# An attention and expert block on 8 cores: which queue loads the second half of x and stores the second tile

## The chip, the cores and the metric

The kernel runs on the 8 cores of one Trainium2 chip, one program on all of them, each with its own tokens. The metric is the device time of the slowest core, in microseconds; lower is better.

## What is computed

`x` is (2, 1024, 128). It is normalised over its last axis. One branch is causal attention with 16 heads of 8 numbers each, the other a router that picks 2 of 8 experts for each token, a gated unit in each expert, and a sum weighted by the router. The result is `x + attention * silu(experts)`.

```python
xn = layernorm(x)
q, k, v = split(xn @ in_proj_w.T + in_proj_b)      # 16 heads of 8
s = softmax(causal(q k^T * 8**-0.5)) v @ out_proj_w.T + out_proj_b
combine = top-2 of softmax(xn @ Wr), made to sum to 1
ffn = sum_e combine[:, e] * ((relu(xn @ Wg[e]) * (xn @ Wu[e])) @ Wd[e])
out = x + s * silu(ffn)
```

## The kernel before, in words

Four cores share a batch. Each takes every fourth token as its own (256 tokens, the output's columns, in two tiles of 128), but reads all 1024 tokens of its batch, since it needs all keys and values. x comes as 8 blocks of 128 tokens (128 partitions x 128 numbers), and lies in DRAM as two halves of four blocks each, `x[0]` and `x[1]`, 256 KB each, 2 KB for each partition.

Every engine has its own list of instructions, written out in its own block, and engines meet only at semaphores. A DMA is issued from the list of an engine too, and its wait stands ahead of it in that list.

SP (lines 365 to 405) issues every transfer of the kernel. First the two halves of x, each with a semaphore of its own (`x_loaded[0]`, `x_loaded[1]`), then `front` (the weights and biases of q and k), `more` (weights of v, masks, router), and the four parts of the experts' gate and up weights. Then it waits for the split terms of k and q, and moves them into `rows` pair by pair, with the experts' down weights between (lines 381 to 399), loads `end` (output weights, the own x, a bias), and stores the output: for each tile it waits for `o_ready[t]`, issues, and at last waits until both stores have landed (lines 402 to 405).

DVE (line 534 on) waits for `x_loaded[0]`, takes `bn_stats` of blocks 0 to 3 (L554), waits for `x_loaded[1]`, takes those of blocks 4 to 7, then `bn_aggr` of all eight (L557). With ACT's Ln and Exp (L462, L464) and four small operations (L560 to L566) this gives each token's mean and scale. Nothing is normalised before all eight blocks have their statistics. DVE then writes xn of blocks 0, 1, 2, 4, 5 (L571), ACT of blocks 3, 6, 7 (L467). PE transposes them (L813), DVE and ACT copy the transposed halves (L575, L471), and PE projects q and k (L820, L821). k and q are then cut into three bfloat16 terms by ACT, DVE and POOL (L476 to L490, L581 to L593, L435), and the router begins (L612, L615, and its exponential on ACT, L493).

PE runs 72 small matmuls on an identity matrix from its start (L804, `keep_warm`), so as to be busy while x is loaded. POOL clears buffers meanwhile, the longest of them `v_all` (L425, L428).

From there on all engines follow one list, `ORDER`, sorted by a table of times written by hand (`AT`, `LAG`): score units `a` for the maxima and `b` for the weights, exponentials, products with v (`pv`), the experts' `up` and `down`. After the list come the last turn and division of the context, its transposition (L1029), ACT's copies of it (L531), the output projection (L1034), DVE's `gated` (L796), and the sum with x: tile 0 of `o_t` by POOL (L451), tile 1 by DVE (L798).

ACT (line 453 on) begins with a load of its function table (L458) and an Ln on a small tile `warm` (L460), and ends with the two copies of L531.

Of the kernel before, what the change touches and what calls it, by code (L numbers as in the profile page):

```python
# [24 lines left out]
P = 128  # L25
# [5 lines left out]
BLOCKS = S // P  # L31
TOK = BLOCKS * OWN
TILES = TOK // P
# [141 lines left out]
def build(nc, x, front, more, w_gate_up, w_down, end, out):  # L175
    ctx = ExitStack()
    with ctx:
        def sb(name, shape, dt=F32):
            return ctx.enter_context(nc.sbuf_tensor(name, shape, dt))

        def sem(name):
            return ctx.enter_context(nc.semaphore(name))
# [3 lines left out]
        x_sb = sb("x_sb", [P, BLOCKS, E])  # L186
# [61 lines left out]
        o_t = sb("o_t", [P, TOK])  # L248


        x_loaded = [sem(f"x_loaded{i}") for i in range(2)]
# [75 lines left out]
        o_ready = [sem(f"o_ready{t}") for t in range(TILES)]  # L327
        stored = sem("stored")
# [3 lines left out]
        HB = BLOCKS // 2  # L332
# [31 lines left out]

        @block.sync
        def _(sp):
            for i in range(2):
                sp.dma_start(x_sb[:, i * HB:(i + 1) * HB, :], x[i]).then_inc(x_loaded[i], 16)
            sp.dma_start(front_sb[:, :], front).then_inc(front_loaded, 16)
            sp.dma_start(more_sb[:, :], more).then_inc(more_loaded, 16)  # L370
            for i in range(EXPERTS // 2):
                sp.dma_start(w_gu[:, 2 * i:2 * i + 2, :, :], w_gate_up[i]).then_inc(gu_loaded[i], 16)

            def load_down(i):
                sp.dma_start(w_d[:, i * 4:(i + 1) * 4, :, :], w_down[i]).then_inc(down_loaded[i], 16)

            def spread(pair, columns, loaded):
                dims = slice(pair * 2 * D, (pair + 1) * 2 * D)
                sp.dma_start(rows[:, pair, columns], terms[dims, :, columns]).then_inc(loaded, 16)

            sp.wait_ge(terms_set, 1)
            sp.wait_ge(k_low, 1)
            sp.wait_ge(k_again, 1)
            sp.wait_ge(k_copied, 1)
            for pair in range(G // 2):
                spread(pair, slice(0, CH), k0_loaded)
            sp.wait_ge(q_low, 1)
            for pair in range(G // 2):
                spread(pair, slice(S, S + TOK), q_loaded)
            sp.wait_ge(k_low, 2)  # L390
            sp.wait_ge(k_again, 2)
            sp.wait_ge(k_copied, 2)
            for pair in range(G // 2):
                spread(pair, slice(CH, S), k1_loaded)
            for g in range(1, GROUPS):
                for pair in range(g * G // 2, (g + 1) * G // 2):
                    spread(pair, slice(0, S + TOK), qk_loaded[g - 1])
                if g < 3:
                    load_down(g - 1)
            sp.dma_start(end_sb[:, :], end).then_inc(end_loaded, 16)  # L400

            for t in range(TILES):
                sp.wait_ge(o_ready[t], 1)
                sp.dma_start(out[:, t * P:(t + 1) * P], o_t[:, t * P:(t + 1) * P]).then_inc(stored, 16)
            sp.wait_ge(stored, 16 * TILES)

        @block.gpsimd
# [46 lines left out]
        def _(act):  # L454
            def chunk(c):
                return slice(c * CH, (c + 1) * CH)

            nc.scalar.preload_act_table_set("natural_log_exp_and_others")  # L458
            act.wait_ge(warm_ready, 1)
            nc.scalar.activation(warm[:, 1:2], warm[:, 0:1], ACT.Ln)  # L460
# [68 lines left out]
            for t in range(TILES):  # L529
                act.wait_ge(context_turned, t + 1)  # L530
                nc.scalar.activation(context_t[:, t * P:(t + 1) * P], ps[:, CONTEXT_BANKS[t], 0:P], ACT.Copy)\  # L531
                  .then_inc(context_t_ready, 1)

        @block.vector
        def _(dve):
# [553 lines left out]
```

## Time and profile before

| | us |
|---|---|
| median of three runs | 72.0 |
| lowest, highest | 71.59, 72.22 |
| the profiled execution's own time | 71.79 |
| its span, first to last instruction, slowest core | 70.0 |
| spans of the eight cores | 69.3 to 70.0 |
| busy in the span: PE, DVE, ACT, POOL | 62.1, 49.2, 40.0, 32.7 |

The span is what the trace shows; 1.8 us of the execution's own time lie around it. Times in the rows are microseconds from the start of a core's span. Busy times of PE come from matmuls whose ends are modelled, so that 89% busy does not mean 89% of its peak. A row's "idle before" and the releaser behind it say for what an engine stood still. The mean share of the DMA engines is high in the first half of the span and near nothing after 38 us, but for the last slice, where the stores are.

### The profile page before, as it was taken

What the parts mean: (1) busy time and instruction counts of PE and PEld (TensorE: products, weight loads), DVE (VectorE), ACT (ScalarE), POOL (GpSimd) and SP (SyncE); (2) the same over time, 40 slices, a digit from 0 to 9 for tenths busy, and PEclk for the clock granted to TensorE, in tenths of its full rate; (3) what the DMA queues carried; (4) which work ended last, traced back from release to release, by engine and by line L of the source; (5) the groups of instructions that cost most, each with busy time, mean ns of one, the idle gap of its engine ahead of it and who ended that gap; (6) DMA issues with size and microseconds to landing.
All of it is one profiled execution on the core that took longest, in us unless ns stands there. A gap on an engine that the chain in (4) does not pass through costs nothing.

```text
span 70.0 us, 2686 instructions; the slowest of 8 cores (69.3 to 70.0 us)
## 1 busy us (share of the span) xinstructions
PE 62.1 (89%) x1140; PEld 44.4 (63%) x1140; DVE 49.2 (70%) x139; ACT 40.0 (57%) x79; POOL 32.7 (47%) x53
## 2 busy tenths in 40 slices
PE   0999079999799999999999999999999999999810
PEld 0999065896667547586558658575785755867500
DVE  1058781898958999996496799998999600696450
ACT  5201574962973633858973395977024799794300
POOL 5999702560796660089994999393000000000020
PEclk9999999999999999999999999999999999999997
DMA  0998999206789998999983000000000000000002
GB/s 1 233 215 261 314 309 325 77 0 122 143 153 101 168 193 243 214 205 232 170 194 91 9 0 0 9 5 9 0 9 0 0 9 0 9 0 9 0 1 74
DMA packets 3612, 7.19 MB, mean 103 GB/s; under 512 B 400, under 2 KB 1680, under 8 KB 3600
## 3 DMA queue, kind: packets, MB, share of 16 engines
q1 hardware_dynamic: 3600, 7.02, 43.0%
q8 instruction: 9, 0.15, 0.9%
q14 instruction: 3, 0.02, 0.2%
HBM read 4.27 MB, written 0.13 MB: 63 GB/s over the span
## 4 chain that ended last, share of the span: by engine, by line
PE 62%; DVE 20%; DMA 6%; ACT 5%; issue 2%; SPq 1%; ACTq 0%
PE ps L847 13%; PE ps L980 12%; PE ps L883 11%; PE ps L917 8%; DVE mx L736 7%; PE ps L952 7%; DMA x_sb<-x 6%; PE ps L923 2%; DVE k_rest L581 2%; DVE terms L587 2%; PE ps L868 2%; ACT terms L481 2%; PE ps L821 2%; PE ps L934 1%; PE ps L963 1%
## 5 line engine op out<-in xcount | busy, mean ns | idle before, releaser
L736 DVE TENSOR_REDUCE mx<-ps 128x2 f32<-128x1024 f32 (+1 forms) x20 | 24.0, 1220 | 3.2 <-PE ps L923 2.2
L518 ACT ACTIVATE probs<-ps 128x1024 f32<-128x1024 f32 (+2 forms) x20 | 17.8, 938 | 8.4 <-PE ps L963 8.2
L847 PE MATMUL ps<-xn_t,w_gu 128*128 128x256 f32 x64 | 16.0, 388 | 0.4 <-ACT up_sb L511 0.4
L441 POOL TENSOR_TENSOR hid<-gate,up_sb 128x256 f32<-128x256 f32 x16 | 11.3, 725 | 5.4 <-ACT up_sb L511 5.1
L448 POOL TENSOR_TENSOR hid<-hid,wide_combine 128x256 f32<-128x256 f32 x16 | 11.1, 728 | 4.7 <-ACT wide_combine L502 4.7
L847 PEld LDWEIGHTS ps<-xn_t,w_gu 128*128 128x128 f32 x64 | 11.4, 190 | 2.9 <-ACT up_sb L511 0.8
L980 PE MATMUL ps<-probs,v_all 128*18 128x256 f32 (+7 forms) x256 | 10.0, 288 | 0.0
L451 POOL TENSOR_TENSOR o_t<-gated,x_bias 128x128 f32<-128x128 f32 x1 | 0.5, 452 | 19.1 <-DVE gated L796 19.1
L510 ACT ACTIVATE gate<-ps 128x256 f32<-128x256 f32 x16 | 6.1, 383 | 5.4 <-PE ps L847 5.3
L917 PE MATMUL ps<-rows 64*64 64x512 bf16 (+1 forms) x96 | 8.2, 354 | 0.2
L804 PE MATMUL ps<-ident_h 128*128 128x128 bf16 x84 | 6.5, 248 | 1.8 <-POOL ident_h L413 1.7
L883 PE MATMUL ps<-hid,w_d 128*32 128x256 f32 (+1 forms) x80 | 7.8, 382 | 0.0
L980 PEld LDWEIGHTS ps<-probs,v_all 128*18 128x18 f32 x256 | 5.6, 97 | 2.8 <-ACT probs L518 1.0
L804 PEld LDWEIGHTS ps<-ident_h 128*128 128x128 bf16 x84 | 6.1, 114 | 2.0 <-POOL ident_h L413 1.7
L952 PE MATMUL ps<-rows 64*64 64x256 bf16 (+7 forms) x256 | 6.8, 227 | 0.0
L952 PEld LDWEIGHTS ps<-rows 64*64 64x64 bf16 x256 | 4.6, 107 | 2.6 <-DVE mx L736 1.1
L883 PEld LDWEIGHTS ps<-hid,w_d 128*32 128x32 f32 (+1 forms) x80 | 4.8, 126 | 2.1 <-issue 0.7
L511 ACT ACTIVATE up_sb<-ps 128x256 f32<-128x256 f32 x16 | 6.1, 383 | 0.0
L917 PEld LDWEIGHTS ps<-rows 64*64 64x64 bf16 x96 | 2.7, 105 | 3.8 <-issue 2.0
L963 PE MATMUL ps<-ident_h,masks_h 64*64 64x64 bf16 x128 | 4.4, 191 | 0.0
L923 PE MATMUL ps<-masks_h,ident_h 64*64 64x256 bf16 x64 | 4.2, 269 | 0.0
L554 DVE BATCH_NORM_STATS2 bn<-x_sb 128x6 f32<-128x128 f32 x8 | 1.7, 280 | 3.1 <-DMA x_sb<-x 3.1
(117 smaller groups left out, 74.8 us busy)
## 6 DMA issues: line engine op xcount, KB each, us to landing
w_gu<-w_gate_up SPq DMA_DIRECT2D x4, 512.0 KB, 8.3
rows<-terms SPq DMA_DIRECT2D x6, 320.0 KB, 6.9
w_d<-w_down SPq DMA_DIRECT2D x2, 512.0 KB, 8.8
x_sb<-x SPq DMA_DIRECT2D x2, 256.0 KB, 3.5
rows<-terms SPq DMA_DIRECT2D x4, 128.0 KB, 3.1
more_sb<-more SPq DMA_DIRECT2D x1, 260.0 KB, 5.1
end_sb<-end SPq DMA_DIRECT2D x1, 192.5 KB, 7.0
front_sb<-front SPq DMA_DIRECT2D x1, 129.0 KB, 3.7
```

Source lines behind the costliest of these rows:

```text
L441: nc.gpsimd.tensor_tensor(hid[:, s // FC, s % FC, :], gate[:, s % GATES, :], up_sb[:, s % GATES, :], ALU.mult).then_inc(hid_ready, 1)
L448: nc.gpsimd.tensor_tensor(hid[:, e, f, :], hid[:, e, f, :], wide_combine[:, e, :], ALU.mult)\
L510: nc.scalar.activation(gate[:, s % GATES, :], ps[:, UP_BANKS[s], 0:TOK], ACT.Relu)
L511: nc.scalar.activation(up_sb[:, s % GATES, :], ps[:, UP_BANKS[s], TOK:2 * TOK], ACT.Copy)\
L518: nc.scalar.activation(probs[:, n % PROBS, :, 0:B_COLS[u]], ps[:, pair:pair + 2, 0:B_COLS[u]], ACT.Exp, scale=SCALE).then_inc(exp_done, 1)
L736: nc.vector.tensor_reduce(found, scores, X, ALU.max).then_inc(a_used, 1)
L804: nc.tensor.matmul(ps[:, WARM_BANK, 0:P], ident_h[:, :], ident_h[:, :], start=True, stop=True)
L847: last = nc.tensor.matmul(ps[:, UP_BANKS[s], i * TOK:(i + 1) * TOK], w_gu[:, e, i, c * P:(c + 1) * P], own_t, start=True, stop=True)
L883: last = nc.tensor.matmul(turn_bank[at, :], w_d[:, e, f, at], hid[:, e, f, :], start=(e == experts[0] and f == 0), stop=(e == experts[-1] ...
L917: last = nc.tensor.matmul(ps[c * HALF:(c + 1) * HALF, PAIR_OF[what] + r, at:at + keys], rows[pair_rows(r), g * G // 2 + c, own], rows[pair ...
L952: nc.tensor.matmul(ps[side * HALF:(side + 1) * HALF, pair + r, at:at + w], of[:, keys:keys + HALF], of[:, S + kb * OWN:], start=(i == 0 an ...
L980: last = nc.tensor.matmul(ps[h * SLOT:h * SLOT + VW, PV_BANK, kb * OWN:TOK], v_all[:, kb, g * G + h, 0:VW], probs[:, n % PROBS, h % 2, at: ...
```

## The change

ACT's queue takes over two of SP's transfers: the load of the second half of x, which becomes ACT's first instruction, ahead of its table load, and the store of the output's second tile, which becomes its last. SP keeps everything else in its order, and still waits at the end for both stores. Semaphores and their waits on DVE are the same.

```diff
         def _(sp):
-            for i in range(2):
-                sp.dma_start(x_sb[:, i * HB:(i + 1) * HB, :], x[i]).then_inc(x_loaded[i], 16)
+            sp.dma_start(x_sb[:, 0:HB, :], x[0]).then_inc(x_loaded[0], 16)
             sp.dma_start(front_sb[:, :], front).then_inc(front_loaded, 16)
...
             sp.dma_start(end_sb[:, :], end).then_inc(end_loaded, 16)
 
-            for t in range(TILES):
-                sp.wait_ge(o_ready[t], 1)
-                sp.dma_start(out[:, t * P:(t + 1) * P], o_t[:, t * P:(t + 1) * P]).then_inc(stored, 16)
+            sp.wait_ge(o_ready[0], 1)
+            sp.dma_start(out[:, 0:P], o_t[:, 0:P]).then_inc(stored, 16)
             sp.wait_ge(stored, 16 * TILES)
...
         def _(act):
+            nc.scalar.dma_start(x_sb[:, HB:BLOCKS, :], x[1]).then_inc(x_loaded[1], 16)
             nc.scalar.preload_act_table_set("natural_log_exp_and_others")
             act.wait_ge(warm_ready, 1)
...
                 nc.scalar.activation(context_t[:, t * P:(t + 1) * P], ps[:, CONTEXT_BANKS[t], 0:P], ACT.Copy)\
                   .then_inc(context_t_ready, 1)
+            act.wait_ge(o_ready[1], 1)
+            nc.scalar.dma_start(out[:, P:TOK], o_t[:, P:TOK]).then_inc(stored, 16)
```

The start of SP's list before, where x is loaded (`x_sb` is x in SBUF, `front_sb` and `more_sb` weights of attention, `w_gu` those of the experts):

```order
0 L365 UNCONDITIONAL_BRANCH
1 L368 DMA x_sb<-x 128x512 x2
2 L369 DMA front_sb<-front 128x258
3 L370 DMA more_sb<-more 128x520
4 L372 DMA w_gu<-w_gate_up 128x1024 x4
```

and now:

```order
0 L365 UNCONDITIONAL_BRANCH
1 L367 DMA x_sb<-x 128x512
2 L368 DMA front_sb<-front 128x258
3 L369 DMA more_sb<-more 128x520
4 L371 DMA w_gu<-w_gate_up 128x1024 x4
```

One of the two issues of x is gone from SP, and everything behind it stands one place earlier.

The start of ACT's list before (the table load, the Ln of `warm`, the scale of each token in `stat`, its part of xn):

```order
0 L453 UNCONDITIONAL_BRANCH
1 L458 ACT_TABLE_LOAD
2 L460 ACTIVATE warm<-warm 128x1
3 L462 ACTIVATE stat<-mv,warm 128x8
4 L464 ACTIVATE stat<-stat 128x8
5 L467 ACTIVATE xn<-x_sb,stat 128x128 x3
```

and now:

```order
0 L451 UNCONDITIONAL_BRANCH
1 L456 DMA x_sb<-x 128x512
2 L457 ACT_TABLE_LOAD
3 L459 ACTIVATE warm<-warm 128x1
4 L461 ACTIVATE stat<-mv,warm 128x8
5 L463 ACTIVATE stat<-stat 128x8
6 L466 ACTIVATE xn<-x_sb,stat 128x128 x3
```

The issue of x's second half stands ahead of ACT's table load and of all its activations.

The end of ACT's list before, behind the last exponentials:

```order
72 L518 ACTIVATE probs<-ps 128x2x448
73 L525 ACTIVATE raw<-ps 128x128 x2
74 L531 ACTIVATE context_t<-ps 128x128 x2
75 L177 UNCONDITIONAL_BRANCH
```

and now:

```order
73 L517 ACTIVATE probs<-ps 128x2x448
74 L524 ACTIVATE raw<-ps 128x128 x2
75 L530 ACTIVATE context_t<-ps 128x128 x2
76 L533 DMA out<-o_t 128x128
77 L177 UNCONDITIONAL_BRANCH
```

The store of tile 1 follows ACT's last copy, with nothing behind it.

## Rows read from the trace of the kernel before

**Rows 1.** The cores: span and mean granted TensorE clock of each.

```profile
core 0: 70.0 us, clock 0.995
...
core 3: 69.9 us, clock 0.991
...
core 7: 69.3 us, clock 0.997
```

**Rows 2.** The chain that ended last, core 0: start, us, what.

```profile
1.17 4.03 DMA x_sb<-x
...
10.30 1.11 PE ps L821 x2
...
17.96 2.86 PE ps L847 x12
```

**Rows 3.** Timeline, DVE and ACT, of cores 0, 3 and 7 in turn: start, us, instruction.

```profile
5.22 0.87 DVE L554 BATCH_NORM_STATS2 bn<-x_sb 128x6 f32<-128x128 f32 x4 [0.63 <-DMA x_sb<-x]
6.13 0.64 DVE L557 BATCH_NORM_AGGREGATE mv<-bn 128x2 f32<-128x6 f32 x8
17.14 0.19 ACT L493 ACTIVATE ps<-rt 128x16 f32<-128x16 f32 x1 [1.25 <-DVE rt L615]
...
3.95 1.85 DVE L554 BATCH_NORM_STATS2 bn<-x_sb 128x6 f32<-128x128 f32 x8 [2.74 <-DMA x_sb<-x]
5.84 0.64 DVE L557 BATCH_NORM_AGGREGATE mv<-bn 128x2 f32<-128x6 f32 x8
16.85 0.19 ACT L493 ACTIVATE ps<-rt 128x16 f32<-128x16 f32 x1 [1.25 <-DVE rt L615]
...
3.73 1.65 DVE L554 BATCH_NORM_STATS2 bn<-x_sb 128x6 f32<-128x128 f32 x8 [2.52 <-DMA x_sb<-x]
5.42 0.64 DVE L557 BATCH_NORM_AGGREGATE mv<-bn 128x2 f32<-128x6 f32 x8
16.64 0.19 ACT L493 ACTIVATE ps<-rt 128x16 f32<-128x16 f32 x1 [1.25 <-DVE rt L615]
```

**Rows 4.** The tile x_sb, core 0: issue durations in ns, issue to landing.

```profile
L368 SPq DMA_DIRECT2D x_sb<-x x2: 373/396/420, 0.7 to 1.2; - x2
...
DMA to landing us min/median/max: 3.0/3.5/4.0
```

**Rows 5.** Timeline of core 0, ACT's first instructions.

```profile
0.74 1.28 ACT L458 ACT_TABLE_LOAD   x1 [0.74 <-PEq L1078]
...
6.80 0.30 ACT L462 ACTIVATE stat<-mv,warm 128x8 f32<-128x8 f32 x1 [4.57 <-DVE mv L557]
```

**Rows 6.** Windows: busy us of PE, PEld, DVE, ACT, POOL, clock, DMA, GB/s; last row core 2.

```profile
1.75:2.50 0.75, 0.75 (x9) 0.75 (x10) 0.00 (x0) 0.48 (x2) 0.75 (x4) 1.00 0.93 199
2.00:4.00 2.00, 2.00 (x22) 2.00 (x21) 0.28 (x2) 0.23 (x2) 1.92 (x6) 1.00 0.92 262
4.50:5.50 1.00, 1.00 (x22) 1.00 (x20) 0.37 (x3) 0.00 (x0) 1.00 (x1) 1.00 0.36 75
...
2.50:3.50 1.00, 1.00 (x12) 1.00 (x11) 0.00 (x0) 0.00 (x0) 0.92 (x3) 1.00 1.06 383
```

**Rows 7.** The end on core 0: timeline, the tile o_t, one window.

```profile
66.91 0.45 POOL L451 TENSOR_TENSOR o_t<-gated,x_bias 128x128 f32<-128x128 f32 x1 [19.05 <-DVE gated L796]
67.17 0.34 DVE L798 TENSOR_TENSOR o_t<-gated,x_bias 128x128 f32<-128x128 f32 x1
67.39 0.83 SPq L404 DMA_DIRECT2D out<-o_t  x2
...
DMA to landing us min/median/max: 1.6/1.7/1.8
...
68.50:68.75 0.25, 0.00 (x0) 0.00 (x0) 0.00 (x0) 0.00 (x0) 0.00 (x0) 1.00 0.14 37
```

**Rows 8.** Core 0, PE: a window (matmuls behind x), and the idle stretch.

```profile
5.00:7.00 2.00, 2.00 (x39) 1.97 (x36) 1.51 (x12) 0.20 (x1) 2.00 (x1) 1.00 0.77 232
...
9.07 0.30 PE L813 MATMUL ps<-ident,xn 128*128 128x128 f32 x1 [1.93 <-DVE xn L571]
```

## The prediction

> **What bounds the kernel now.** I read the cores first [rows 1]: all eight stand between 69.3 and 70.0 us, and the metric is the slowest, core 0. Then its chain of waits in order of time [rows 2]. The reader is to see two things. The chain begins with a transfer, x_sb<-x from 1.17 to 5.20 us, and everything up to the first gate activations is one dependent line through DVE, ACT and PE: statistics, normalising, turning, projections, the split of k. From 17.96 us on it is nearly all TensorE work laid end to end. So whatever the prologue loses or gains is carried to the end, as no other supply comes late enough to hide it. The chain ends with DVE's last operation, its half of o_t, and behind it stand the stores.
>
> The change touches only the two ends. In the middle SP's list is the same, and SP's next issue after w_gu waits for the k terms, not for an earlier issue.
>
> **How far the start is carried.** [rows 3] gives DVE's and ACT's rows on three cores. On core 0 bn_stats (L554) is in two groups of four, with 0.63 us idle between them; the second starts at 5.22 and ends at 5.22 + 0.87 = 6.09, bn_aggr starts at 6.13, and the router's exponential (L493) at 17.14. On core 3 the eight run back to back from 3.95 for 1.85 us, aggregation at 5.84, L493 at 16.85. On core 7 they run 1.65 us from 3.73, aggregation at 5.42, L493 at 16.64. From core 3 to core 0 the shift is 0.29 at both places: one to one. From core 7 to core 3 it is 0.42 at the first and only 0.21 at the second. On core 7 something else holds the line for the missing 0.21 us once the statistics are that early; which work it is matters less than where it begins. So the prologue has a floor: aggregation earlier than about 5.42 + 0.21 = 5.63 brings nothing, later costs one to one. Core 0 stands 0.50 above that floor, and the spans of [rows 1] repeat this order.
>
> **The load of x, part by part.** Before, SP issues the two halves (256 KB each) one behind the other, from 0.74 and about 1.17 us, and then front, more and w_gu. An issue takes 0.37 to 0.42 us; the halves land 3.0 and 4.0 us after their issue [rows 2, 4], so at about 3.7 and at 5.20 on core 0. After, ACT's first instruction is the issue of the second half. ACT's list starts at 0.74 us [rows 5], as SP's does, so that issue moves forward by 0.43 us (1.17 to 0.74), and front, more and w_gu behind it on SP by one issue too.
>
> ACT pays one issue, some 0.40 us, ahead of its table load: the load then ends at 0.74 + 1.28 + 0.40 = 2.42 us, and ACT, after one small Ln, has nothing to do until 6.80 (4.57 us idle [rows 5]). Cost nothing; the cover is ten times the price.
>
> What does the half itself gain? The transfers, not the issues, fill the time. The windows [rows 6] show it: in 1.75 to 2.50 us core 0 moved 199 GB/s at a DMA share of 0.93, in 2.00 to 4.00 us 262 GB/s at 0.92; core 2 moved 383 GB/s in one microsecond of the same stretch. What the earlier issue can use is the room in the first stretch: (383 - 199) x 0.75 us = 138 KB, at 383 GB/s 0.36 us. The bounds for the arrival of all 512 KB are 0 (engines as busy as they look by the share of 0.93) and 0.43 us (all of the issue's advance). I take 0.36, from 5.20 to 4.84 us.
>
> The important point is that both halves are now in flight at once. Before, the first half was served ahead of the second, and DVE did four of its eight bn_stats (until 5.22 - 0.63 = 4.59) while the second half was still coming. With two queues fed at the same moment I expect each engine to alternate between them, so that the first half is complete only about when the second is: the overlap is gone. Then core 0: both halves at 4.84, eight bn_stats back to back 4.86 + 1.65 = 6.51, aggregation at 6.53 in place of 6.13: +0.40 us, above the floor, so it all counts. Core 7, whose halves needed no overlap to run back to back, starts later as well but has 0.21 us of floor.
>
> The Trainium skill, "DMA: Bandwidth & Descriptors", section "Issuing engines are not separate DMA queues", says the same against this change: transfers started by different engines run on the same 16 DMA engines and interleave, and only the issue time on the sequencer is saved. By this case's numbers that rule gives at most the 0.43 us of issue, and the interleaving is what I price above; the trace of before has all its loads on one queue and cannot show it.
>
> **The store, part by part.** Core 0 [rows 7]: POOL's half of o_t is ready at 66.91 + 0.45 = 67.36, DVE's at 67.17 + 0.34 = 67.51. SP issues both stores from 67.39 in 0.83 us; with some 0.42 us for one, the second begins at about 67.82, although its data was ready at 67.51. It lands 1.8 us after its issue (the first 1.6), near 69.6, and the span ends at 70.0. Between 68.50 and 68.75 us the engines moved 37 GB/s at a share of 0.14 [rows 7]: a gap between the bursts of the two stores, so there is room. After, ACT, whose last copy is long done, issues the second at 67.51 + 0.02 = 67.53: 0.29 us earlier. The bounds: a gain of 0.29, and 0 if ACT starts its issue late or if stores side by side take as long as one behind the other. I take 0.29, for that gap. SP still waits for both; nothing is queued behind ACT's new wait but the end of its program.
>
> **The sum.** +0.40 - 0.29 = +0.11 us on the profiled execution: 71.79 to 71.90 us. The median of the runs shown, 72.0, stands 0.2 above the profiled run; I predict 72.1 us on that scale. About 1% (0.72 us) is what a measurement of this kernel can tell from no change.
>
> **Rivals.**
> (B) *The order is kept*: the first half is still served first, only the second comes earlier. For it: SP's and ACT's issues start together, and a half is only 128 pieces of 2 KB, so a DMA engine may finish its pieces of one before it turns to the other. Against: nothing makes the first half the one that wins on all 16 engines, and DVE waits for all 16. Price: the second half lands at 5.20 - 0.36 = 4.84 (4.77 with the whole 0.43), so that core 0 gains 0.36 to 0.43 us; core 3, whose halves already run back to back, keeps its 69.9 and gains 0.2 at most down to the floor. The slowest core gains 0.1 to 0.4, with the store 0.4 to 0.7 us: 71.3 to 71.6, likeliest 71.5.
> (C) *Interleaved, and no advance*: slower than before. Both halves complete at core 0's 5.20, eight bn_stats end at 6.87, +0.77; with -0.29 for the store 72.5, and 72.8 if the store gives nothing. For it: the engines' share is already 0.92 to 0.93, and front and more, now 0.43 us earlier on SP's queue, press on the second half; in 4.50 to 5.50 us core 0 moved only 75 GB/s [rows 6], a stall that catches whatever is still in flight. Against: the room in the first stretch. It decides from a landing of both halves later than 4.71 us: there aggregation comes 0.29 us late, as much as the store gives back.
> (D) *The clock*: PE idles 1.93 us on core 0, between its warm-up matmuls and 9.07 [rows 8], and the granted clock in those windows is 1.00, the higher level (2.4 GHz). With +0.40 the idle stretch is 2.3 us. If that lost the clock, the matmuls at the start would run at the pace seen before it rose, 22 in 2.0 us [rows 6] where later 39 ran [rows 8]; L821's 1.11 us on the chain [rows 2] would grow by 0.77 of itself, and the transposes ahead of it (L813) likewise, together about +1.4 us: 73.5. Against it: core 0 already idles 1.93 us with no loss.
> (E) *The store does not do what it says*, with the start as in the forecast: 72.4.
>
> **Chances.** Forecast 0.40 (its own range 71.8 to 72.4), B 0.30, C 0.20, D 0.04, E 0.06. Faster by over 1% (under 71.3) needs B with its whole advance on every core, which I give just under half of B's mass, 0.14. Slower by over 1% (over 72.7): a third of C, D and a little of E, 0.13. Within 1%: 0.73. The range for 8 in 10 takes B's likelier half and C: 71.3 to 72.7.
>
> **What would show it.** Right: DVE's first bn_stats starts after 4.3 us on most cores and its eight run back to back; bn_aggr on the slowest core at 6.3 to 6.7; L493 moved by the same amount; the two stores issued by different queues within 0.2 us, and the last landing 1.8 us after DVE's o_t ends (before 2.1). Wrong: the first bn_stats still at 3.7 (B), bn_aggr after 6.8 (C), a granted clock under 1.00 between 7 and 12 us (D), ACT's store issued later than 0.1 us after o_t (E), or a change between 18 and 66 us, where I expect none.

## The result, and the profile after

The changed kernel takes 74.11 us (median of 5 runs, 73.97 to 75.12), the kernel before 71.9 in runs taken beside them (71.59 to 72.22): 1.0324 times as long, with an interval of 1.0288 to 1.036. The forecast was 72.1 us, with a range up to 72.7; the time lies outside it. The profiled execution took 73.97 us, its span 72.2. One thing is needed to read some numbers below: in part of the executions, of the kernel before too, the granted clock is 0.81 over most of the span on two or more cores, and they take some 78 us; but for one ratio below, which says so, the ratios leave these out.

The cores after, span and mean granted TensorE clock:

```profile
core 0: 69.7 us, clock 1.000
core 1: 72.0 us, clock 0.964
core 2: 71.2 us, clock 1.000
core 3: 69.6 us, clock 0.995
core 4: 71.6 us, clock 0.976
core 5: 69.4 us, clock 0.994
core 6: 72.2 us, clock 0.976
core 7: 69.4 us, clock 1.000
```

Before, all stood within 0.7 us [rows 1]. Now four (0, 3, 5 and 7, at 69.4 to 69.7) are as early as ever, and four are late by up to 2.8 us. So this is no added piece of work, which all would show, but an arrival that differs by core, and a second thing on the cores whose mean clock fell. The chain of core 6, the slowest (start, us, what), to be held against [rows 2]:

```profile
0.74 5.14 DMA x_sb<-x
...
12.18 1.81 PE ps L822 x2
```

The chain still begins with x, but its transfer takes 5.14 us. The two projections L822 take 1.81 us, before (L821) 1.11. The timeline of the same core (start, us, instruction, count, idle time before it), which answers to [rows 3, 5, 8]; SPq and ACTq are issues of DMAs:

```profile
0.74 0.37 SPq L367 DMA_DIRECT2D x_sb<-x  x1
0.74 0.40 ACTq L456 DMA_DIRECT2D x_sb<-x  x1
1.17 1.28 ACT L457 ACT_TABLE_LOAD   x1 [1.17 <-PEq L1079]
...
5.90 1.65 DVE L555 BATCH_NORM_STATS2 bn<-x_sb 128x6 f32<-128x128 f32 x8 [4.69 <-DMA x_sb<-x]
7.58 0.64 DVE L558 BATCH_NORM_AGGREGATE mv<-bn 128x2 f32<-128x6 f32 x8
10.52 1.65 PE L814 MATMUL ps<-ident,xn 128*128 128x128 f32 x8 [1.94 <-DVE xn L572]
19.72 0.19 ACT L492 ACTIVATE ps<-rt 128x16 f32<-128x16 f32 x1 [1.25 <-DVE rt L616]
...
69.77 0.34 DVE L799 TENSOR_TENSOR o_t<-gated,x_bias 128x128 f32<-128x128 f32 x1
...
70.14 0.36 ACTq L533 DMA_DIRECT2D out<-o_t  x1
```

Three places are to be seen. Both issues of x start at 0.74 and the table load ends 0.43 us later than before, as forecast. The eight bn_stats run back to back, but from 5.90. From aggregation to the router's exponential there are 12.14 us, where before there were 11.01 on core 0. Core 2 tells the two losses apart, since it aggregates at the same 7.58 and keeps its clock:

```profile
7.58 0.64 DVE L558 BATCH_NORM_AGGREGATE mv<-bn 128x2 f32<-128x6 f32 x8
10.52 1.09 PE L814 MATMUL ps<-ident,xn 128*128 128x128 f32 x8 [2.39 <-DVE xn L572]
18.59 0.19 ACT L492 ACTIVATE ps<-rt 128x16 f32<-128x16 f32 x1 [1.25 <-DVE rt L616]
```

It needs 11.01 us to its exponential, and the transposes take 1.09 us, against 1.65 on core 6 at a granted clock of 0.50, the lower level (1.2 GHz). Core 6 in windows (us of PE, PEld, DVE, ACT, POOL, granted clock, DMA share, GB/s):

```profile
1.75:2.50 0.75, 0.75 (x9) 0.75 (x10) 0.00 (x0) 0.74 (x2) 0.75 (x4) 1.00 0.21 55
2.50:3.25 0.75, 0.75 (x10) 0.75 (x9) 0.00 (x0) 0.17 (x1) 0.67 (x3) 1.00 0.98 311
3.25:4.25 1.00, 1.00 (x12) 1.00 (x11) 0.00 (x0) 0.00 (x0) 1.00 (x2) 1.00 1.31 283
4.25:5.25 1.00, 1.00 (x12) 1.00 (x10) 0.00 (x0) 0.00 (x0) 1.00 (x2) 1.00 0.66 96
...
10.84:14.24 3.40, 3.40 (x11) 2.12 (x10) 1.10 (x4) 0.99 (x4) 0.40 (x1) 0.50 0.65 230
```

By 4.25 us this core had moved 0.75 x 55 + 0.75 x 311 + 283 = 557 KB, more than the 524 KB (2 x 256 KiB) that x is, and yet x was not complete. The sizes of the packets tell what came: those of x have 2048 bytes, those of front 1032, those of more 2080. Core 6's DMA from 0 to 4.25 us, and then, from 0 to 2.15 us, that of cores 6 and 7:

```profile
DMA packets 322, 0.56 MB, mean 131 GB/s; under 512 B 28, under 2 KB 72, under 8 KB 322
...
DMA packets 0, 0.00 MB, mean 0 GB/s; under 512 B 0, under 2 KB 0, under 8 KB 0
...
DMA packets 21, 0.04 MB, mean 20 GB/s; under 512 B 0, under 2 KB 0, under 8 KB 21
```

Of the 322 packets, 246 are x's (504 KB), 44 those of `front` and 4 those of `more` (53 KB together), and 28 the small writes of semaphores. At 4.25 us, 16 of x's 256 packets had not ended, and then came a microsecond of 96 GB/s, the stall of [rows 6]: two of the 16 took 1.22 and 1.61 us, where the median of x's packets is 0.08. The other late cores are alike, with 27, 20 and 50 packets of x open at 4.25 (cores 1, 2 and 4). On the early ones there are 0, 5, 0 and 0, and in the kernel before at most 3 on any core. The other loads had moved only 12 and 21 KB on cores 1 and 4 by then, so their bytes do not account for the delay. The records fit this reading, which no run isolates: x's last pieces are still in flight when the stall comes.

The account of core 6 against core 0 before [rows 3, 7]: aggregation 6.13 to 7.58, +1.45; from there to the exponential 11.01 to 12.14, +1.13; the 50 us from there to DVE's o_t, nothing (50.37 and 50.39); from the end of o_t to the end of the span 2.49 to 2.09, -0.40. The sum is 2.18, and the spans are 70.0 and 72.2.

The cores' rows show one thing more. Of each two neighbours (0 and 1, 2 and 3, 4 and 5, 6 and 7) one is late and one is not. So it is in all five executions: in their 20 pairs the spans differ by 1.3 to 4.1 us, in the profiled execution of the kernel before by at most 0.6. The late one is the one whose first packet of x starts later: at 2.31 us against 1.76 (cores 1 and 0), 1.82 against 1.72 (2 and 3), 2.27 against 1.72 (4 and 5), 2.19 against 1.74 (6 and 7). The profiled executions of the four kernels below that load x like the changed one (the load alone, ACT's issue behind its table load, 96 and 112 warm-ups) repeat this in all their 16 pairs. A later start alone is not enough, since core 3 of the kernel before starts at 2.30 us too and has x by 4.9. That neighbours compete for their loads is thus likely, but no kernel here was run on one core of each pair alone.

### The profile page after: what moved, and what is told of

Read it like the earlier page. It is cut to its first block, busy times and chain, and to the rows that moved or that the text cites. A ratio compares the mean times of both kernels' runs of the same rounds, so it can differ in the third digit from the quotient of the medians.

```text
span 72.2 us, 2686 instructions; the slowest of 8 cores (69.4 to 72.2 us)
## 1 busy us (share of the span) xinstructions
PE 65.0 (90%) x1140; PEld 46.8 (65%) x1140; DVE 49.1 (68%) x139; ACT 40.0 (55%) x79; POOL 32.8 (45%) x53
## 4 chain that ended last, share of the span: by engine, by line
PE 63%; DVE 19%; DMA 7%; ACT 5%; issue 2%; ACTq 0%
PE ps L848 13%; PE ps L981 12%; PE ps L884 10%; PE ps L918 8%; DMA x_sb<-x 7%; DVE mx L737 7%; PE ps L953 7%; PE ps L822 3%; DVE bn L555 2%; PE ps L814 2%; PE ps L924 2%; DVE k_rest L582 2%; DVE terms L588 2%; PE ps L869 2%; ACT terms L480 2%
## 5 line engine op out<-in xcount | busy, mean ns | idle before, releaser
L805 PE MATMUL ps<-ident_h 128*128 128x128 bf16 x84 | 7.9, 280 | 1.7 <-POOL ident_h L411 1.7
L805 PEld LDWEIGHTS ps<-ident_h 128*128 128x128 bf16 x84 | 7.5, 133 | 2.0 <-POOL ident_h L411 1.7
```

What stands on the lines that cost most here:

```text
L805: nc.tensor.matmul(ps[:, WARM_BANK, 0:P], ident_h[:, :], ident_h[:, :], start=True, stop=True)
```

## The experiments

The theory at this point: x is late on some cores because the second half no longer stands ahead of front, more and the gate weights but beside them. Rivals: x is late because two queues share the DMA engines at all; ACT's issue itself is late or slow; the clock alone is the loss. The first four kernels divide the change.

**The store alone.** From the kernel before, only the second store to ACT's queue:

```diff
-            for t in range(TILES):
-                sp.wait_ge(o_ready[t], 1)
-                sp.dma_start(out[:, t * P:(t + 1) * P], ...
+            sp.wait_ge(o_ready[0], 1)
+            sp.dma_start(out[:, 0:P], ...
...
+            act.wait_ge(o_ready[1], 1)
+            nc.scalar.dma_start(out[:, P:TOK], ...
```

> x is loaded as before, only the second store goes by ACT's queue. Theory T (the loss is at the load of x: its last pieces land late beside front and more, and the longer idle of TensorE costs its clock): 71.6 us, 0.3 below the kernel before's 71.9, since the changed kernel's last landing came 1.5 us after ACT's issue and the store's 0.29 us are real. Rival S (the ACT-issued store or the second queue costs time at the end): 72.5 to 74.

The one run with the clock kept took 71.82 us, beside 71.92 for the kernel before: no verdict on 0.3 us from one pair. More runs of the same kernel, on another chip:

> e1 once more, beside e16 and for an interval, since e1's chip lowered clocks in both kernels. Theory T: the load of x is as in the kernel before, the store saves 0.2 to 0.3 us: 0.996 of the kernel before (71.6 us against 71.9), last landing 1.75 us after DVE's half of o_t in place of 2.1. Rival S (nothing or a loss at the store): 1.000 or above.

71.47 us (12 runs) against 71.78, a ratio of 0.9959, interval 0.993 to 0.9988. It is the only version here whose interval lies below the kernel before. Its end on core 0, timeline, where before SP issued both stores in 0.83 us [rows 7]:

```profile
67.20 0.33 DVE L799 TENSOR_TENSOR o_t<-gated,x_bias 128x128 f32<-128x128 f32 x1
...
67.56 0.37 ACTq L533 DMA_DIRECT2D out<-o_t  x1
```

The second issue stands 0.03 us behind the end of DVE's o_t (67.53), not 0.29, and both stores land in 1.6 us.

**The load alone.** From the kernel before, only x[1] to ACT's queue, ahead of the table load; both stores by SP.

> Only the second half of x goes by ACT's queue, both stores by SP's. Theory T: 74.4 us (the changed kernel's 74.1 plus the 0.29 of the store), four or so cores with aggregation (L558) after 7.0 us and some granted clocks near 0.97. Rival S: 72 or below.

74.5 us (74.09 to 75.59), where the one execution of the kernel before with its clock kept took 71.92 on this chip: the whole loss is here. Cores 1, 2, 4 and 7 aggregate between 7.21 and 8.57. Core 1, timeline, and its transfers of x:

```profile
6.90 1.64 DVE L554 BATCH_NORM_STATS2 bn<-x_sb 128x6 f32<-128x128 f32 x8 [5.68 <-DMA x_sb<-x]
8.57 0.64 DVE L557 BATCH_NORM_AGGREGATE mv<-bn 128x2 f32<-128x6 f32 x8
19.59 0.19 ACT L493 ACTIVATE ps<-rt 128x16 f32<-128x16 f32 x1 [1.25 <-DVE rt L615]
...
DMA to landing us min/median/max: 6.1/6.2/6.3
```

In the profiled execution no core lost the clock, against the expectation, although PE stood idle 3.36 us on this one; its exponential stands at aggregation + 11.02. In the other three executions one to three cores have a mean clock of 0.94 to 0.977. An arrival late enough costs the two microseconds without any clock.

**The companions held back.** The changed kernel, with SP waiting for both halves before it issues front:

```diff
             sp.dma_start(x_sb[:, 0:HB, :], x[0]).then_inc(x_loaded[0], 16)
+            sp.wait_ge(x_loaded[0], 16)
+            sp.wait_ge(x_loaded[1], 16)
             sp.dma_start(front_sb[:, :], front).then_inc(front_loaded, 16)
```

> The changed kernel, but SP waits until both halves of x have landed before it issues front, more and w_gu. Theory T: with nothing beside them both halves land at 4.0 to 4.5 us on every core (they moved 320 to 360 GB/s until 3.75 us), aggregation near 6.0 to 6.2, no clock lost, 71.6 us. Rival Q (a half issued by ACT lands late by itself: its first piece started 0.5 us after SP's): both halves still at 5.5 to 6 us on some cores, 74 us. If instead the later front and more become what the projections wait for, L822 starts behind front's landing.

Its total (78.41) is not comparable, since four cores ran at 0.81 from about 15 us on. The start was over by then. Core 0, timeline and a window:

```profile
3.87 1.65 DVE L557 BATCH_NORM_STATS2 bn<-x_sb 128x6 f32<-128x128 f32 x8 [2.65 <-DMA x_sb<-x]
...
3.25:4.25 1.00, 1.00 (x12) 1.00 (x11) 0.39 (x2) 0.00 (x0) 1.00 (x2) 1.00 0.22 82
```

The engines are nearly idle after 3.25, since nothing stands beside x, and it lands at 4.08 to 4.74 on seven cores, and at 5.18 on core 1. The two halves still come together, so the interleaving costs DVE's overlap and no more. Three of the four cores at full clock span 69.1, 69.2 and 70.1. The fourth, core 7, spans 71.1: more now landed at 13.07, so that holding everything back has a price of its own. Over all five executions 18 cores kept their clock, and 16 of them span 70.4 or less, where in the changed kernel 18 of 40 span over 71. That the companions make x late is shown; how they do it is not, as their few KB on cores 1 and 4 say.

To see whether front alone suffices, the same waits one line lower, between front and more:

> The changed kernel, but SP waits for both halves of x between front and more, so that front (129 KB in rows of 1032 bytes) is the only transfer beside x. Theory T asks which companion makes the late pieces: if front alone is enough, some cores have x after 5.4 us and the time is 73 or more; if it takes more and w_gu (the bytes behind it), x lands by 4.9 on all cores as it did with all three held (4.1 to 5.2), and the time is 71.6 to 72 unless more comes too late for the router.

73.17 us (72.58 to 73.86). bn_stats start at 4.31 to 5.04 on seven cores and at 5.71 on core 6: between the two cases. So front takes a part, and more and the gate weights the rest, as far as four executions at slightly lowered clocks can tell.

**The second queue without splitting x.** From the kernel before, x[0], x[1], more and the rest stay on SP; only the issue of front goes to ACT, as its first instruction. If the alternation of queues is what hurts, this should hurt too, though both halves are still in order.

> The kernel before, both halves of x and both stores by SP, but front issued by ACT's queue as its first instruction. It tells a second queue beside x from a split x. Theory T (what shares the engines with x makes it late): the pieces of x give way to front's 129 KB and the halves land 0.2 to 0.5 us later than before, with late pieces on some cores, 72.2 to 73. If only the split of x between two queues does harm: 71.9 or below.

74.35 us, ratio 1.0278 (1.0241 to 1.0316), nearly the whole loss with a load of 129 KB. Core 6, timeline and a window:

```profile
4.00 0.87 DVE L554 BATCH_NORM_STATS2 bn<-x_sb 128x6 f32<-128x128 f32 x4 [2.79 <-DMA x_sb<-x]
6.62 0.87 DVE L554 BATCH_NORM_STATS2 bn<-x_sb 128x6 f32<-128x128 f32 x4 [1.74 <-DMA x_sb<-x]
...
19.42 0.19 ACT L493 ACTIVATE ps<-rt 128x16 f32<-128x16 f32 x1 [1.26 <-DVE rt L615]
...
4.25:5.25 1.00, 1.00 (x14) 1.00 (x13) 0.62 (x4) 0.00 (x0) 1.00 (x2) 1.00 0.24 39
```

The first half is about in its old place, the second 1.4 us later than in [rows 3]. At the 328 GB/s that this core moves from 3.25 to 4.25 us, 129 KB take only 0.4 us. The rest is the stall again: 12 packets of x were still open at 4.25, one of them took 1.91 us, and the next microsecond moved 39 GB/s. Cores 1, 4 and 6 show a clock of 0.50 here too. What matters is what stands beside x, not who issues x.

**ACT's issue behind its table load.** Two lines of the changed kernel swapped, to see if the table load and the issue disturb each other:

> The changed kernel, but ACT issues the second half of x behind its table load, near 2.0 in place of 0.75 us. Theory T: the first half, now alone with nothing beside it at its start, lands at 3.3 to 3.9 us again and DVE takes four bn_stats early; the second half shares the engines with front and more for its whole length and lands at 5.5 us or later on every core, so aggregation is at 6.5 or later on every core, 73 to 75 us. If interleaving with the first half were the whole cause, the second half would land by 5.2 and the time would be 72.

The premise fell. Core 0, timeline:

```profile
0.74 1.28 ACT L456 ACT_TABLE_LOAD   x1 [0.74 <-PEq L1079]
0.78 0.37 ACTq L457 DMA_DIRECT2D x_sb<-x  x1
```

The issue does not wait for the table load, so this was the changed kernel over again: 74.46 us, ratio 1.0293 (1.0224 to 1.0363), two cores (aggregation at 7.58 and 8.14) with the clock lost. It tells nothing apart, but shows the loss a second time.

**ACT's issue late.** To restore the order (first half first, and its overlap), the issue was put behind the Ln of `warm` and a wait for POOL's early `parts_set`, at 2.50 us:

```diff
-            nc.scalar.dma_start(x_sb[:, HB:BLOCKS, :], x[1]).then_inc(x_loaded[1], 16)
...
             nc.scalar.activation(warm[:, 1:2], warm[:, 0:1], ACT.Ln)
+            act.wait_ge(parts_set, 2)
+            nc.scalar.dma_start(x_sb[:, HB:BLOCKS, :], x[1]).then_inc(x_loaded[1], 16)
```

> The changed kernel, but ACT's issue of the second half waits until POOL has cleared combine_parts, near 2.5 us, 1.7 us later (behind the table load alone it had still been issued at 0.78 us). Theory T: the first half lands at 3.2 to 3.9 us on most cores, as in the kernel before, and DVE takes its four bn_stats early; the second half then shares the engines with front, more and w_gu and lands at 5.5 us or later on most cores, aggregation at 6.4 or later, 73 to 75 us. Rival I (the interleaving of the two halves is what makes the late pieces): the second half has landed by 5.3 and the time is 72 to 72.5.

85.15 us, far above the 73 to 75 expected, ratio 1.1864 (1.1769 to 1.1959). This is the ratio that holds lowered clocks: in each of the four executions at least four cores have a mean clock of 0.82 to 0.84. Core 0, timeline, transfers of x, and two windows:

```profile
2.50 0.40 ACTq L460 DMA_DIRECT2D x_sb<-x  x1
...
10.11 0.87 DVE L556 BATCH_NORM_STATS2 bn<-x_sb 128x6 f32<-128x128 f32 x4 [5.39 <-DMA x_sb<-x]
...
DMA to landing us min/median/max: 3.1/5.3/7.6
...
6.00:10.00 4.00, 1.62 (x30) 1.45 (x26) 0.00 (x0) 0.00 (x0) 2.25 (x3) 1.00 0.89 289
12.20:19.00 6.80, 5.05 (x13) 3.41 (x14) 3.49 (x13) 3.17 (x8) 0.86 (x2) 0.50 0.22 87
```

The second half takes 7.6 us from its issue, while the engines move 289 GB/s, under a quarter of it x. Its first packet starts at 5.73 us, 3.2 us behind the issue. A queue that joins late, beside one already filled, is served far worse than by halves. All eight cores ran at 0.50 for most of 12.2 to 19 us. The four cores that kept 1.00 later on span 76.0 to 76.7.

**The clock.** Three kernels change only the number of PE's warm-up matmuls (`WARMING`, 72). The changed kernel with 96:

> The changed kernel with 96 in place of 72 warm-up matmuls. If the clock was lost for the longer idle stretch of TensorE (theory T's second part), no core shows a clock below 1.00 between 7 and 18 us and the slowest is at 71.2 to 71.5 us of span like core 2 of the changed kernel (late x, clock kept): 73.1 us. If the clock had another cause: 74.1.

74.26 us (73.28 to 75.08), not the 73.1 expected. Late cores aggregate at 7.11 to 7.88; one of them (core 1, idle 2.10) still lost the clock and spans 72.4, the others did not and span up to 71.3. Fewer losses, not none: over all executions 5 of 32 cores have a mean clock under 0.98, in the changed kernel 15 of 40. With 112, so that PE is busy nearly until xn comes:

> The changed kernel with 112 warm-up matmuls, which end 2 us later than 72 do (near 9.6 us where the clock rises early). Theory C: no core shows the lower clock between 7 and 18 us, also those with aggregation after 7 us, and each core's L492 is at aggregation + 11.0 or at the end of the warm-up plus 8.1; 72.5 to 73.3 us. Rival: the late cores still lose their clock as one did with 96, and the time is 74.

Core 3, timeline and a window:

```profile
8.12 0.64 DVE L558 BATCH_NORM_AGGREGATE mv<-bn 128x2 f32<-128x6 f32 x8
11.06 1.09 PE L814 MATMUL ps<-ident,xn 128*128 128x128 f32 x8 [1.32 <-DVE xn L572]
19.14 0.19 ACT L492 ACTIVATE ps<-rt 128x16 f32<-128x16 f32 x1 [1.25 <-DVE rt L616]
...
10.00:18.00 8.00, 6.80 (x40) 5.44 (x41) 5.87 (x16) 5.87 (x11) 2.62 (x3) 1.00 0.37 120
```

No core is under 1.00 between 7 and 18 us, and the exponential stands at aggregation + 11.02 even after the latest arrival of this run. The total, 73.85 us (ratio 1.0293, 1.0199 to 1.0387), is above what was expected: on the three cores where x is earliest the longer warm-up itself now holds the line (exponential at 18.66 to 18.84, floor 16.6). The opposite, the kernel before with 40, where x comes early and only PE's idle time grows:

> The kernel before with 40 in place of 72 warm-up matmuls, so that TensorE stands idle some 2 to 4 us ahead of its transposes although x is as early as before. Theory C (TensorE's idle stretch costs the clock, late x only lengthens it): several cores show 1.2 GHz (0.5) somewhere between 7 and 18 us, and their exponential L493 comes 0.7 to 1.1 us later than aggregation + 11.0; 72.8 to 73.5 us. Rival: the clock falls only where x is late (aggregation after 7 us), so none falls here, and the time is 71.9 to 72.4.

73.49 us, ratio 1.0242 (1.0142 to 1.0342). Core 6, timeline and a window:

```profile
5.29 0.64 DVE L557 BATCH_NORM_AGGREGATE mv<-bn 128x2 f32<-128x6 f32 x8
8.55 1.06 PE L813 MATMUL ps<-ident,xn 128*128 128x128 f32 x8 [2.44 <-DVE xn L571]
17.41 0.19 ACT L493 ACTIVATE ps<-rt 128x16 f32<-128x16 f32 x1 [1.25 <-DVE rt L615]
...
10.10:13.40 3.30, 3.30 (x6) 1.65 (x5) 0.93 (x2) 1.60 (x3) 1.35 (x2) 0.50 0.86 305
```

Aggregation is as early as before (5.40 on this core), and the exponential comes 12.1 us behind it, on all cores 11.9 to 12.5. Idle time of PE ahead of the first real matmuls costs 0.8 us here (17.41 against the floor of 16.64) and up to 1.5 on other cores (core 1: 5.81 + 11.01 = 16.82, measured 18.33), with x on time. The clock's records of cores 0, 4 and 5 stand at 1.00 throughout, but their transposes (L813) take 1.94 us, as they do on core 1 at a recorded 0.50, and 1.09 in the kernel before: they ran at the lower clock too, and the record missed it.

**Holding the companions in the kernel before.** If alternation is the harm, x alone on SP's queue, with the store by ACT, might beat everything. SP waits for x_loaded[0] before front:

> Both halves of x by SP, one behind the other, only the second store by ACT, and SP waits for the landing of x's first half before it issues front, more and w_gu. Theory T (x's last pieces are late because front and more run beside them): the first half lands by 3.9, the second by 4.6 us on all cores, aggregation (L558) at or below 5.7 us, which is the floor, every undisturbed core at 69.0 to 69.3 us of span, 71.3 us in all against 71.9 before. Rival Q (the lateness of some pieces is the memory's at that hour, whatever is in the queues): the second half still lands at 4.9 to 5.2 us on two or more cores, and the time is 71.6. Rival M (front and more come too late when held): L822 or the cast of masks start behind their landing and the time is above 71.9.

73.14 us against 72.35, ratio 1.0108 (1.0073 to 1.0143), on a chip that put cores of both kernels at 0.81 for some 7 us from 17 us on, this one for longer. The start did what was hoped: x complete by 4.35 on seven cores (5.29 on core 5), the exponential at its floor, 16.64, on seven, and the cores at full clock span 69.1 to 69.3, core 5 69.7. On another chip:

> e5 once more, since its chip lowered the clock (0.81) behind 17 us on most cores in both kernels. Theory T: on cores with full clock the span is 69.0 to 69.3 us wherever the second half landed before 4.5, and the time 71.2 to 71.6 against 71.9 to 72.0 before. Rival H (starting all cores at once, at the floor, itself brings the lower clock behind 17 us): the kernel before keeps its clock on this chip and this one does not, with spans of 70 to 71.5 on cores whose x was early.

One run took 71.77 us, five about 77.8, with the clock at 0.81 from 14 us on; the kernel before had 71.55 to 72.01 and four of seven such runs. Last, holding them until both halves are in, beside those further runs of the store alone:

> Both halves of x by SP, the second store by ACT, and SP waits for both halves before front, more and w_gu: nothing is beside x at all. Theory T: the halves land by 3.9 and 4.5 us on every core (with front released at 3.7 by e5 and e15, three of 16 cores still had the second half at 5.16 to 5.29), aggregation at or below 5.6, undisturbed cores at 69.1 to 69.3 us, 71.2 us in all, 0.990 of the kernel before. Rival Q (some late pieces come without any companion): a core still has x after 5 us and the time is 71.6. Rival M (more comes too late): on some core L493's successor comes later than aggregation + 11.0, as on core 7 of e3 (more at 13.1 us), and the time is 72 or more.

One run took 71.58 us, five 77.7 to 78.0 at a clock of 0.85, where on the same chip none of 12 runs of the store alone and none of 17 of the kernel before took over 73.6. So the earlier x shows no gain: the exponential is at its floor on seven cores, yet 71.58, from one execution, is not below the 71.47 of the store alone, and the low clock comes more often. Core 3 in that run, timeline:

```profile
3.52 0.87 DVE L557 BATCH_NORM_STATS2 bn<-x_sb 128x6 f32<-128x128 f32 x4 [2.30 <-DMA x_sb<-x]
5.31 0.87 DVE L557 BATCH_NORM_STATS2 bn<-x_sb 128x6 f32<-128x128 f32 x4 [0.92 <-DMA x_sb<-x]
5.37 0.33 SPq L371 DMA_DIRECT2D front_sb<-front  x1
```

Nothing stood beside x there, and the second half still came at 5.3. Fourteen packets of x that started between 2.79 and 3.41 us took 0.92 to 1.46 us each, and 91 of x's 256 were still open at 4.25. A late piece thus has a second source besides the companions, which the runs leave open.

## Why the prediction was wrong, by its steps

**The arrival of both halves: the step that failed.** It was bounded by 0 and 0.43 us of advance, and put at 4.84. Measured: 5.6 to 6.1 us on the four late cores; core 6 is complete at 0.74 + 5.4 = 6.1, 0.9 us later than core 0 before. The bounds held only what the earlier issue can give, and priced the loads behind x as if they stayed behind it. They did for x[0]. For x[1], on the other queue, front, more and the gate weights stand beside it, and it completes among them. Its packets also start 0.3 to 1.1 us behind those of x[0], although both issues stand at 0.74. The three kernels that take them away, leave front, or put front on a second queue show this from three sides (4.1 to 4.7 on seven cores and 5.2 on one; between; as late as the change). The room read in 1.75 to 2.50 us was the wrong row to reason from: on core 6 after it held 55 GB/s, and what is short is the time from 4.25 to 5.25, mostly the stall of 4.50 to 5.50 that the prediction cited for rival C. C named the pressing, but gave it zero advance at worst, 0.77 of loss, where 1.45 was measured. Bytes and issue times were the only terms, and the term that was missing is that x still has packets open when the stall comes. The neighbour was no term either.

**The interleaving: right, its cost too high.** First and second half come 0.2 to 0.5 us apart, and the eight bn_stats run back to back on all eight cores. Where x is on time this costs less than the 0.40 forecast for core 0: the four early cores aggregate at 5.91 to 6.19, where 6.53 was forecast. The Trainium skill, "DMA: Bandwidth & Descriptors", section "Queues, rings and completion order", has an engine serve its queues in turn. The traces agree where both queues start together. That only issue time is saved by another issuing engine (the Trainium skill, the same page, section "Issuing engines are not separate DMA queues") is not the whole effect here: the load alone took 74.5 us for an advance of 0.43 us. The measurement decides.

**One to one, with a floor: right.** The exponential stands 11.0 us behind aggregation on every core of the changed kernel that kept its clock, as on the latest ones of the load alone and of 112 warm-ups (8.57, 8.12), and the floor is 16.64.

**The clock: the mechanism right, its chance (0.04) too low.** The reason against it, 1.93 us idle without loss, did not protect: core 6 idled 1.94 and lost it, +1.13 us where 1.4 was priced. The warm-up kernels show idle time to be the cause: shortened to 1.32 us or less (112), none lost; lengthened with x on time, the late exponential on all. The length alone doesn't decide one case, though: 2.10 lost it, 2.39 and 3.36 did not. What decides between these is open.

**The store: right.** Forecast -0.29; 0.31 us in the medians of the store alone, -0.40 in the tail of the account. ACT's issue cost nothing, and between 18 us and o_t nothing moved, as forecast.

**What stays open**: why one of two neighbours starts its transfers later and why that costs it x here and not in the kernel before (core 6 at 5.9, core 7 at 4.3), why the engines stall at 4.2 to 5.3 us, and why holding loads back brings the clock of 0.81 more often.

## What to carry to other kernels

A load that heads the critical chain should be alone at the front of one queue, ahead of everything else; moving part of it, or a small load behind it, to a second queue saves an issue of 0.4 us and puts other loads beside it, which made it 1.45 us late here, and took another 1.1 where the clock was lost. The issue time does not bound such a change, and the bytes beside the load do not either: 129 KB cost 1.4 us. Look where the load's last packets stand when the transfers stall, on both cores of a pair, and ask how long TensorE idles if the load is late. At the end of this kernel the same change was safe: two stores, nothing behind them, 0.3 us gained.

## What the runs showed of the hardware that was not expected

- A DMA issued from ACT's list behind a table load starts at 0.78 us, during the load (0.74 to 2.02).
- A queue that joins 1.8 us later beside a filled one took 7.6 us (core 0) to land 256 KB, where the first half took 3.1 in the same run.
- 32 fewer warm-up matmuls cost 1.7 us in the median; the loss stands between aggregation and the exponential. On three cores the granted clock's record stays at 1.00 while the transposes take 1.94 us in place of 1.09.
- Of each two neighbouring cores one got x late: spans 1.3 to 4.1 us apart in 20 of 20 pairs of the changed kernel.
- A packet of 2 KB, 0.08 us in the median, took up to 1.61 us in the changed kernel and 1.91 with front on ACT's queue.
- The lowered clock came to two neighbouring cores alone in all five such executions of the last kernel (about 0.85 on cores 0 and 1, or 2 and 3), with the other two of that die at 0.976 or more.
- With x alone in flight the second half still came at 5.2 to 5.3 us on one core of eight, in the profiled executions of two kernels.
